# Self attention turns a tile's probabilities in the next step, with statistics a step sooner and the setup of cross attention laid out anew

### Which function is being tuned?

```python
x = x + self_attention(layernorm(x), weight_qkv, weight_out)            # 16 heads of 16, causal over 32 positions
x = x + latent_cross_attention(layernorm(x), ctx, seg_id, W_kvc, ...)   # 16 heads, latent keys of 64, rope part of 64
x = x + ternary_feed_forward(x, weight, bias)                           # x normalised (layernorm, rms), quantised
...
# self attention, for each of 64 columns n
attn = softmax(where(causal, einsum('lnhd,mnhd->nhlm', q * SCALE, k), -inf))
out = einsum('nhlm,mnhd->lnhd', attn, v) @ weight_out.T
# cross attention, for each of 32 rows b
kv_c = ctx @ W_kvc;  q_c = x @ W_dq;  k_rope = rope(kv_c @ W_kr);  q_rope = rope(q_c @ W_qr)
scores = (q_nope . k_nope + q_rope . k_rope) * scale
good = (k_ids <= seg_id) & (k_ids >= seg_id - 8)
out = softmax(where(good, scores, -1e30)) @ v @ W_o
```

### What was edited?

In the first half VectorE turns tile i - 1 in step i, behind the mask and maximum of tile i, and makes the statistics of tile i + 3 instead of i + 2; loads of x come a step sooner with them. TensorE makes keys ahead of values, and the transposed x gets another place in PSUM. The products are split around the weighted values of the last steps, the projections of the last steps come ahead of them, and key groups 0 to 2 are made at the end of the first half. The rotations of key groups 0 and 1 move into the second half. The window mask is made from one square on ScalarE and one comparison, in place of two comparisons and a sum on VectorE.

```diff
 def self_finished(i, p):
-    if i < NT:
+    if i < NT - 1:
         return [(i - 3, 1 - p)] if live(i - 3) else []
-    return {NT: [(NT - 3, 1 - p), (NT - 2, p)], NT + 1: [(NT - 1, p)]}.get(i, [])
+    return {NT - 1: [(NT - 4, 1 - p), (NT - 3, p)], NT: [(NT - 2, p)], NT + 1: [(NT - 1, p)]}.get(i, [])
...
-        a_t = bank[0][:, 0:E].rearrange("p (k t) -> p k t", k=KT)
+        a_t = bank[1][:, E:2 * E].rearrange("p (k t) -> p k t", k=KT)
...
-        product_turns = {NT - 1: range(0, 7), NT: (7, 8), NT + 1: (9, 10)}
-        key_turns_a, row_turns_a = {NT + 1: 0, NT + 2: 1, NT + 3: 2}, {NT + 2: 0, NT + 3: 1}
-        key_turns_b, row_turns_b = {-1: 3}, {-1: 2, 0: 3}
+        product_turns = {(NT - 1, 0): range(0, 3), (NT - 1, 1): range(3, 7), (NT, 0): (7, 8), (NT, 1): (9, 10)}
...
 # SyncE, step_a
-                if live(i + 2) and i >= 0:
-                    load_x(i + 2, p)
+                if live(i + 3) and i >= 0:
+                    load_x(i + 3, 1 - p)
...
 # SyncE, step_b
                 if i == -1:
                     spread_keys(0)
-                    spread_keys(1)
                 if live(i + 1):
                     swap_halves(i + 1)
+                if i == -1:
+                    spread_keys(1)
...
 # GpSimd, step_a
-                if live(i + 2):
-                    inverse_root(i + 2, p, a_mean, mv, ve, a_var, rstd, a_rstd)
+                if i == -2:
+                    inverse_root(0, p, a_mean, mv, ve, a_var, rstd, a_rstd)
+                if live(i + 3):
+                    inverse_root(i + 3, 1 - p, a_mean, mv, ve, a_var, rstd, a_rstd)
...
 # ScalarE, step_a
                 if live(i + 1):
                     queries(i + 1, 1 - p)
+                    keys(i + 1, 1 - p)
                 if live(i):
                     exps(i, p, L, SELF_SCALE, a_diff, a_norm, a_exp)
-                if live(i + 1):
-                    values(i + 1, 1 - p)
+                if i >= NT - 1:
+                    products_out(i, 0)
                 if live(i - 1):
                     even_heads_out(i - 1, 1 - p)
                 if live(i + 1):
-                    keys(i + 1, 1 - p)
+                    values(i + 1, 1 - p)
...
+                if i >= NT - 1:
+                    products_out(i, 1)
+                if i == NT + 1:
+                    squared_window()
+                    keys_out(0)
+                    keys_out(1)
+                    key_rows_out(0)
...
+            def squared_window():
+                eng.wait_ge(window_steps, 1)
+                eng.activation(window[:, :, :], window[:, :, :], ACT.Square).then_inc(window_steps, 1)
...
 # ScalarE, step_b, behind the evictions of the queries
+                if i == -2:
+                    keys_out(2)
+                    key_rows_out(1)
+                if i == -1:
+                    key_rows_out(2)
+                    keys_out(3)
+                if i == 0:
+                    key_rows_out(3)
...
 # TensorE, step_a
                     queries_a(i + 1, 1 - p)
+                    keys_a(i + 1, 1 - p)
                     values_a(i + 1, 1 - p)
-                last_steps = i >= NT
+                last_steps = i >= NT - 1
                 if last_steps and live(i - 2):
                     project_a(i - 2, p)
+                if last_steps:
+                    make_products(i, 0)
                 if live(i - 1):
                     weigh_a(i - 1, 1 - p)
-                if live(i + 1):
-                    keys_a(i + 1, 1 - p)
...
+                if last_steps:
+                    make_products(i, 1)
+                if i == NT + 1:
+                    keys(0)
+                    keys(1)
+                    key_rows(0)
+                    keys(2)
+                    key_rows(1)
...
 # VectorE, setup and step_a
-                    eng.tensor_scalar(window2, window[:, :, :], 0.0, NEG, ALU.is_gt, ALU.mult).then_inc(window_steps, 1)
...
-                    eng.tensor_scalar(window[:, :, :], window[:, :, :], -float(LOOKBACK), NEG, ALU.is_lt, ALU.mult).then_inc(window_steps, 1)
...
-                    eng.tensor_tensor(window[:, :, :], window[:, :, :], window2, ALU.add).then_inc(window_steps, 1)
+                    eng.tensor_scalar(window[:, :, :], window[:, :, :], (LOOKBACK // 2) ** 2 + 1.0, NEG, ALU.is_gt, ALU.mult).then_inc(window_steps, 1)
...
             def step_a(i, p):
-                for t, parity_t in self_finished(i, p):
-                    residual_a(t, parity_t)
                 if live(i):
                     mask_a(i, p)
                     row_max(i, p, L, a_masked, a_max)
-                if live(i + 2):
-                    statistics(i + 2, p, xall[:, i + 2, :], x_in[p], nth(i + 2, p), stat, mv, a_stat, a_mean, a_xh)
+                if live(i - 1):
+                    turn_p(i - 1, 1 - p)
+                if i == -2:
+                    statistics(0, p, xall[:, 0, :], x_in[p], nth(0, p), stat, mv, a_stat, a_mean, a_xh)
                 if live(i + 2):
                     standardise(i + 2, p, xall[:, i + 2, :], mv, rstd, xh, a_rstd, a_xt_ps, i + 1, a_xh)
+                for t, parity_t in self_finished(i, p):
+                    residual_a(t, parity_t)
+                if live(i + 3):
+                    statistics(i + 3, 1 - p, xall[:, i + 3, :], x_in[1 - p], nth(i + 3, 1 - p), stat, mv, a_stat, a_mean, a_xh)
                 if live(i):
-                    row_sum(i, p, L, a_exp, a_sum, a_rec)
+                    sums(i, p, L, a_exp, a_sum)
                 if live(i - 1):
                     merge_heads(i - 1, 1 - p)
                 if live(i):
-                    turn_p(i, p)
+                    reciprocals(i, p, a_sum, a_rec)
                 setup_a(i)
-                if i in (NT + 2, NT + 3):
-                    rope_keys(i - NT - 2)
...
 # VectorE, step_b
                 if live(i - 2):
                     quantise(i - 2, p)
+                if i in (-2, -1):
+                    rope_keys(i + 2)
                 if live(i + 1):
                     add_rope(i + 1, 1 - p)
```

### What does the profiler show before the change?

How to read it: one execution, slowest core, us unless ns; L and a number is a source line. 1 busy time by engine, 2 the same in 40 slices (tenths; PEclk the granted TensorE clock), 3 DMA queues, 4 the chain that set the end, 5 groups by cost and what they waited for, 6 DMA issues and landing times. The chain is left out here.

```text
span 415.4 us, 10569 instructions
## 1 busy us (share of the span) xinstructions
PE 345.9 (83%) x4140; PEld 260.6 (63%) x4140; DVE 302.7 (73%) x603; ACT 168.1 (40%) x350; POOL 160.5 (39%) x214
## 2 busy tenths in 40 slices
PE   0959888988879958779999999999999999998760
PEld 0848766777658436567666676766667666674440
DVE  1257676767552555795988998898898889889853
ACT  1243434343423442434543553454356345435421
POOL 1142434343434010235363554536355453635223
PEclk9997999999985986989999999999999999999996
DMA  6670433111110122312220331132033113202000
GB/s 172 203 303 5 119 114 102 32 53 33 36 29 14 47 56 65 89 33 58 65 67 11 77 78 36 42 77 67 13 77 77 32 45 78 63 2 64 14 13 25
DMA packets 18657, 26.84 MB, mean 65 GB/s; under 512 B 5233, under 2 KB 14257, under 8 KB 18481
## 3 DMA queue, kind: packets, MB, share of 16 engines
q1 hardware_dynamic: 18176, 25.32, 22.1%
q10 hardware_dynamic: 432, 0.85, 0.8%
HBM read 12.53 MB, written 4.19 MB: 40 GB/s over the span
## 5 line engine op out<-in xcount | busy, mean ns | idle before, releaser
L281 POOL TENSOR_TENSOR pn<-pe,ri 128x512 f32<-128x512 f32 (+1 forms) x31 | 45.3, 1462 | 80.2 <-DVE ri L990 80.2
L273 POOL TENSOR_TENSOR sd<-sm,mx 128x512 f32<-128x512 f32 (+1 forms) x31 | 46.2, 1491 | 62.9 <-DVE mx L982 62.8
L862 PE MATMUL bank<-wvo,ctxo 128*128 128x256 f32 x256 | 62.4, 387 | 2.7 <-ACT ctxo L573 2.7
L862 PEld LDWEIGHTS bank<-wvo,ctxo 128*128 128x128 f32 x256 | 46.1, 190 | 10.4 <-ACT ctxo L573 4.7
L643 PE MATMUL bank<-xt,wqkv 128*128 128x128 f32 x256 | 39.4, 301 | 1.6 <-issue 1.1
L801 PEld LDWEIGHTS bank<-qct,wq_rope 96*128 96x128 f32 x256 | 31.5, 200 | 12.6 <-issue 11.8
L478 ACT ACTIVATE pe<-sd 128x512 f32<-128x512 f32 (+1 forms) x32 | 26.9, 840 | 28.9 <-POOL sd L273 28.7
L635 PE MATMUL bank<-ident,xh 128*128 128x128 f32 x64 | 14.2, 307 | 28.4 <-DVE xh L969 27.0
L557 ACT ACTIVATE st<-quad 128x1024 f32<-128x1024 f32 x16 | 16.4, 1023 | 52.0 <-PE quad L820 52.0
L643 PEld LDWEIGHTS bank<-xt,wqkv 128*128 128x128 f32 x256 | 33.7, 204 | 4.9 <-issue 1.4
L801 PE MATMUL bank<-qct,wq_latent 96*128 96x128 f32 x256 | 36.0, 286 | 0.0
(11 more groups left out here) (113 smaller groups left out, 669.0 us busy)
## 6 DMA issues: line engine op xcount, KB each, us to landing
q_sw<-q_sin SPq DMA_DIRECT2D x64, 128.0 KB, 2.3
xall<-x SPq DMA_DIRECT2D x16, 128.0 KB
qq<-w_o SPq DMA_DIRECT2D x1, 2048.0 KB, 12.4
x_dram<-x SPq DMA_DIRECT2D x16, 128.0 KB
xall<-x_dram SPq DMA_DIRECT2D x16, 128.0 KB, 2.2
out<-res SPq DMA_DIRECT2D x16, 128.0 KB, 1.7
kall<-kall SPq DMA_DIRECT2D x8, 128.0 KB, 2.5
wqkv<-w_qkv_t ACTq DMA_DIRECT2D x2, 384.0 KB, 6.7
```

The source lines that it names most:

```text
L273: eng.tensor_tensor(sd[:, p, 0:m].rearrange("p (h k) -> p h k", h=H), sm[:, p, 0:m].rearrange("p (h k) -> p h k", h=H), mx[:, p, :, None]. ...
L281: eng.tensor_tensor(pn[:, p, 0:m].rearrange("p (h k) -> p h k", h=H), pe[:, p, 0:m].rearrange("p (h k) -> p h k", h=H), ri[:, p, :, None]. ...
L862: last = eng.matmul(b_y, ctxo[:, p, h, :], wvo[:, h, :], start=h == 0, stop=h == HP - 1)
```

### What were the times without the change?

| what | value |
|---|---|
| time, median of 3 runs | 418.14 us |
| profiled execution: time, span | 417.53 us, 415.4 us |
| busy over the span: PE, DVE, ACT, POOL | 345.9, 302.7, 168.1, 160.5 us |
| self attention's mask (L976): first and last of 16 starts | 18.0, 121.5 us |
| granted TensorE clock, 60 to 90 us; 120 to 130; 130 to 140 | 1.00; 0.61; 0.71 |
| first scores of cross attention (L820) | 168.08 us |

### Did it help?

The changed kernel takes 406.36 us (median of 4 runs, 403.26 to 409.19) against 418.35 us (4 runs, 416.94 to 421.86): ratio 0.97, 95% interval 0.9607 to 0.9792. It is faster, by about 12 us. Medians here are of all executions of a kernel; ratios leave out the two that ran over 1.5% longer than the fastest of their kernel (416.24 and 416.42 us, one each in the third and fourth experiment, whose medians without them are 411.64 and 410.21 us).

A forecast was written before the change was run, and what follows sets the result against it. The prediction took VectorE's two waits to set the self-attention step, and TensorE to bound it afterwards. From 418.1 us it took 10 for the steps and 2.5 for the change of halves: about 405.5 us, range 398 to 413.

The forecast's parts named there:

- VectorE's in-order list with its two waits set the step: Self-attention half: VectorE's ordered work and waits of 1.3 and 0.7 us set a step of about 6.7 us.
- I take the new bound to be TensorE: Self-attention steps after the change: TensorE, nearly full, limits a step at about 5.95 us; with friction 6.05.
- a loop of 5.8 us: Self-attention step: scores, mask, maximum, difference, exponential, sum, merge and next scores stay a closed loop of some 5.8 us.
- The term of the steps, 10 us: Self-attention half: each step gets 0.65 us shorter, over fifteen steps 10 us.
- The term of the change of halves, 2.5 us: Between the halves: the first cross tile's statistics could come 3 us sooner, of which 2.5 us were counted.
- the 421 us that the forecast gave for that case: First cross scores: queued key-group evictions and rotations delay them by more than the steps gain, ending slower; chance 0.07.
- their rotations gate the scores: Start of the second half: key groups 2 and 3 still gate the first cross scores, so 2.5 of 3 us count.
- the second half is untouched: Second half, cross attention: the change gains or loses nothing there, so no term in the sum.

The follow-up runs named there:

- third: The changed kernel with the turn of the probabilities back at the end of the tile's own step, statistics still a step sooner: 412.76 us, ratio 0.9844.
- fourth experiment: The changed kernel with a tile's statistics back in the step of its standardisation, the turn still a step later: 412.83 us, ratio 0.9855.

### Why was the prediction right, and where its terms were off?

The main cause of the 12 us is the shorter step of self attention. With the two waits of VectorE taken out of the step and the change of halves left as before, the kernel took 408.88 us, 8.8 less than the kernel before; with the new change of halves alone it took 412.84 us, 4.8 less. The forecast had 10 for the one and 2.5 for the other.

- **That VectorE's in-order list with its two waits set the step** was right. The old step of 6.74 us held a wait of 1.3 us for the root and of 0.7 us for the normalised probabilities; both are gone from the trace, and an undisturbed step takes 5.91 us, in which VectorE waits 0.98 us for TensorE's scores instead. Taking out one of them alone, in the new order of the rest, gave less than half of those 0.83 us: with the turn back in its own step a step took 6.45 us, with the statistics back in theirs 6.63. In the first VectorE waited for the normalisation again (1.16 us) and for the exponentials (0.61); in the second the residual behind the delayed standardisation held up TensorE's projection for 0.90 us.
- **"I take the new bound to be TensorE"** was the step that failed, though the length was close: 5.95 us was forecast for it, 5.91 measured for a step. With two of four value matmuls left out, TensorE had 0.54 us to spare in a step and the step stayed at 5.91. The bound is a loop of VectorE: its list from mask to merge (4.77 us), 0.26 to the next scores, and 0.88 from their start to the next mask. The forecast had a loop of 5.8 us as the looser bound, but led it through difference and exponential; that branch had 0.27 us to spare (the exponentials ended at 79.45, their sum began at 79.72). That the number came out so close was luck in part: TensorE was busy for 5.76 of the 5.91 us, so the two bounds lie 0.15 us apart.
- **The term of the steps, 10 us, was too large** for the profiles of the changed kernel. By the last of self attention's 16 masks 8.3 us were gained, 7.8 in a second execution; 1.3 of the 8.3 lie ahead of the first mask, so the fifteen steps gave 7.0. (With the new steps and the old change of halves 10.2 were gained by then, 8.5 of them in the fifteen steps.) Two things took the rest. Five of the eleven steps from the fifth mask on are 6.3 to 6.8 us long, so the mean is 6.26 us and the saving 0.44 a step, not 0.65. In three of the five TensorE has gaps that no wait on another engine explains (0.64 to 0.86 us; 0.86 in the queries of the step from 63.38 to 70.21), and in a fourth its weighted values took 1.14 us instead of 0.85. In the fifth, of 6.71 us, VectorE waited for a load of x; the same wait of 0.6 us stands in that step of every profile in which both changes of the step are in:

```profile
91.58 0.43 DVE L980 BATCH_NORM_STATS2 stat<-xall 128x6 f32<-128x256 f32 x1 [0.62 <-DMA xall<-x]
```

  The other thing is a longer wait of that kind before the fifth mask. The statistics that come a step sooner ask for their tile of x sooner, and its load was issued at 22.06, behind the weights of cross attention, the last of which (2 MB, issued at 21.19, in the old kernel at 17.91) took 11.8 us to land. VectorE waited 4.17 us for it, and the step in which that happened took 10.7 us (26.70 to 37.40) in place of the old kernel's 8.15 (32.19 to 40.34). The timeline of the changed kernel there:

```profile
21.19 0.83 SPq L322 DMA_DIRECT2D qq<-w_o  x1
...
22.06 2.45 SPq L296 DMA_DIRECT2D xall<-x  x2
...
33.55 0.43 DVE L980 BATCH_NORM_STATS2 stat<-xall 128x6 f32<-128x256 f32 x1 [4.17 <-DMA xall<-x]
```

- **The term of the change of halves, 2.5 us, was too small**, if it is taken as what the new layout alone gave, 4.8 us (3.2 to 7.1 by its interval). In the traces 3.9 us of it can be named: the statistics of the first cross tile came that much sooner behind their load (1.93 us instead of 5.79; 2.07 and 2.10 in two other executions that have this layout, and 5.81 in the one with the new steps and the old change of halves). In the first profile of the changed kernel the whole of it reached the second half: from the statistics to the first cross scores it took 18.9 us, as before (18.8), at the same granted clock of 0.73.

```profile
149.32:168.08 18.76, 13.65 (x69) 11.51 (x69) 9.13 (x18) 5.19 (x12) 2.21 (x6) 0.73 0.23 55
134.01:152.90 18.89, 14.39 (x74) 12.07 (x73) 13.44 (x24) 6.74 (x15) 2.21 (x6) 0.73 0.27 65
```

  In other executions that stretch went with the clock: 16.9 us at 0.90 with the new change of halves alone, 21.6 at 0.61 in the second execution of the changed kernel, where nothing was gained from the last mask to the first cross scores (47.1 us, before 46.6). At equal clock the key groups, queued behind the first cross tile, did not push those scores back, and no execution of the changed kernel, 403.3 to 410.1 us, came near the 421 us that the forecast gave for that case. Nor did their rotations gate the scores: the last one ended at 150.91, the scores began at 152.90, 0.26 us behind the end of the next tile's queries on TensorE.
- **That the second half is untouched** was right, though the first profile of the changed kernel seemed to deny it with 251.6 us against 247.3. A second execution of the same kernel took 247.2 us there, with the same 1512 matmuls at a granted clock of 0.98 instead of 0.96; the difference is TensorE's granted clock.

So 405.5 us was met by two errors of size that nearly cancel, which was luck: 8.8 and 4.8 us by the times of the two parts alone, 8.3 and 3.9 by the first profile of the changed kernel, in place of 10 and 2.5.

### What carries over to other kernels?

When an engine that works in order waits twice in a step, look for what each wait hides: taking one away shifts the work behind it, and here neither alone, in the changed order of the rest, brought the step below 6.45 us, while both together gave 5.91. Then ask which loop is the next longest: here it was the same engine's list, closed through another engine, with that other engine only 0.15 us behind. When a consumer is moved a step later or a producer a step sooner, follow the producer's own input too, here a load in a queue behind 2 MB of weights. And compare two kernels by stretches at the same granted clock: of what the first profile of the changed kernel showed outside the steps, the 4.3 us lost were not the change, and the 3.1 us gained before the first load of the second half aren't shown to be of it.

### What did the runs show of the hardware?

- The same program is granted a different TensorE clock at the same place in different executions. The 32 matmuls of the query products took 2.93 us in one execution of the changed kernel, at a granted clock of 1.00, and 5.38 in another, at 0.50, and the stretch from the last mask to the load of x1 18.9 and 23.4 us. In both TensorE had waited 2.5 us for a residual just before it began the products. The Trainium skill, "TensorE: Matmul & The Clock Gate", section "What's actually happening", says that the clock has two levels, full and half, set by how busy TensorE has lately been; the two durations, a ratio of 1.84, agree with a stretch mostly at either level. The second half of the kernel shows the same on a larger scale: over all profiles, of this kernel and its variants and of the one before, it took 247.2 to 247.5 us at 0.98 or 251.6 to 251.8 at 0.96. That two executions of one program differ so is shown by these runs; what decided between them was not tried.
- TensorE has gaps of 0.6 to 0.9 us within or between groups of small matmuls, with no wait on another engine in the profile. In the changed kernel, by its timeline:

```profile
63.27 0.19 PEld L656 LDWEIGHTS bank<-xt,wqkv 128*128 128x128 f32 x1
...
64.20 1.95 PE L656 MATMUL bank<-xt,wqkv 128*128 128x128 f32 x16 [0.86 <-issue]
```

The step around this one took 6.83 us (63.38 to 70.21) instead of 5.91. In the old kernel such gaps fell into the slack of VectorE's waits: there one of 1.13 us left its step at 6.74. What fills them stays open.
